# Graph convolution with residual and layer norm: the output of one node tile in each iteration of the edge loop instead of all tiles behind it

## The chip, the core and the metric

One Trainium2 chip; the program runs on one of its cores. The metric is device time in microseconds, as the median of several executions. Engines: TensorE (PE; its weight loads are PEld), VectorE (DVE), ScalarE (ACT), GpSimd (POOL), and SyncE (SP), which issues DMAs. Each has its own queue of instructions and works them off in order; semaphores join them.

## The reference

3125 nodes with 160 features (64 scalars and 32 vectors of 3), 103125 directed edges sorted by their target node. In short:

```
h_s = s @ lin1_ws * a;  h_v = v x lin1_wv * a            # per node
w1..w5 = split(silu(edge_scalars @ fc_w1) @ fc_w2)       # per edge, 224 weights
m = products of w, h[edge_src] and edge_attr             # 96 scalars, 128 vectors
agg = segment_sum(m, edge_dst) / sqrt(16)                # per node
pre = s @ sc_ws * a + agg_s @ lin2_ws * a  (vectors alike)
out = concat(silu(pre_s[:64]), sigmoid(pre_s[64:96]) * pre_v)
y = x + out;  return (y - mean(y)) / sqrt(var(y) + 1e-5) # per node
```

## The kernel before

Node features lie across in SBUF (`xa`, `xb`: channels on the partitions, 3200 node columns), edge data is read in pairs of units. A unit is 896 consecutive edges (7 tiles of 128), an iteration takes one pair of units, and there are 58 pairs. Ahead of the loop TensorE multiplies h for all nodes, ScalarE scales it and writes it to a table in DRAM, and VectorE works out from the first and last target node of each unit how many windows of 32 nodes a pair needs (`passes`; `passes_i` is read by every engine as its loop counts, released by `s_ctl`).

In an iteration GpSimd gathers the 14 tiles' rows of the table by the source index (L384), into buffers of their own; before it refills a buffer it waits until VectorE has multiplied it (`s_prod`). TensorE makes the edge MLP's hidden layer for the next iteration in two halves (L748), the edge weights (L758, `mlp_pair`), and for each of the 8 groups of tiles the sum over a window of nodes (L778, `sum_group`): the products against a selector, which VectorE makes from one-hot rows and edge attributes (L595, L608). ScalarE does the silu (L440) and copies a unit's sums out of PSUM (L475); TensorE turns them (L794, L800, `turn`) and VectorE adds them to the accumulators `acc_k` and `acc_c` (L622, `add_sums`), whose columns are all nodes. VectorE's main work is `multiply` (L569, L578), the products of edge weights and gathered rows.

Behind the loop come the 25 node tiles one after another: seven matmuls each into one of six PSUM banks (L845), sigmoid on ScalarE (L483), gate, residual and statistics on VectorE (L682 to L694). The root of the variances is taken in three batches on ScalarE (L492, with a change of its function table there and back), the reciprocal on VectorE (L700), and the normalising on GpSimd and VectorE (L269). SyncE stores the tiles in five pieces (L345, L348).

The order of the work is the order in which each engine's block is written out; nothing reorders it.

Of the kernel before, what the change touches and what calls it, by code (L numbers as in the profile page):

```python
# [34 lines left out]
I32 = mybir.dt.int32  # L35
# [11 lines left out]
WINDOW = 32  # L47
PROD = 2 * S_CH + 9 * V_CH
# [47 lines left out]
def build(nc, xa_d, xb_d, x_d, src_d, dst_tiles_d, dst_units_d, attr_d, edges_d, node_d, weights_d, out_d, n_nodes, n_edges):  # L96
# [7 lines left out]
    max_passes = math.ceil((n_nodes + 1) / WINDOW)  # L104
# [57 lines left out]
    y_all = arena[:, y_at:y_at + node_tiles * FEAT].rearrange("p (i c) -> p i c", c=FEAT)  # L162
    Y_FIRST = SLOTS
# [4 lines left out]
    small = sb("small", [P, 2 * O_S + 2 * FEAT + 2 * 6])  # L168
    eps = sb("eps", [P, 1])
    gate_sb = small[:, 0:2 * O_S].rearrange("p (s c) -> p s c", s=2)  # L170
    stage_y = small[:, 2 * O_S:2 * O_S + 2 * FEAT].rearrange("p (s c) -> p s c", s=2)
    bn = small[:, 2 * O_S + 2 * FEAT:].rearrange("p (s c) -> p s c", s=2)
    moments = sb("moments", [P, node_tiles * 2])
    std = sb("std", [P, node_tiles])
# [8 lines left out]
    out_ps = banks[0:6]  # L183
# [7 lines left out]

    NORM_SPLIT = (0, 9, node_tiles - 8, node_tiles)
# [19 lines left out]
    s_rows = sem("unit_rows_multiplied")  # L212
# [20 lines left out]
    s_xr = [sem("first_x_rows_loaded"), sem("last_x_rows_loaded")]  # L233
    s_fin = sem("output_multiplied")
    s_gate = sem("gate_ready")
    s_yv = sem("residual_ready")
    s_mom = sem("moments_ready")
    s_std = sem("std_ready")
    s_rstd = sem("reciprocal_of_std_ready")
    s_norm = sem("rows_normalised_by_gpsimd")  # L240
    s_norm_v = sem("rows_normalised_by_vector")
    s_out = sem("output_stored")

# [13 lines left out]
    STORE_SPLIT = (0, 9, node_tiles - 8, node_tiles - 4, node_tiles - 1)  # L257
    NORM_DVE = node_tiles - 6

    def batch_parts(a, b):  # L260

        if b < node_tiles:
            return [(P, a, b)]
        return [(P, a, b - 1), (last_rows, b - 1, b)]

    def normalise(eng, i):
        rows = last_rows if i == node_tiles - 1 else P
        y = y_all[0:rows, i, :]
        return eng.tensor_scalar(y, y, moments[0:rows, 2 * i:2 * i + 1], std[0:rows, i:i + 1],  # L269
                                 ALU.subtract, ALU.mult)  # L270

    with nc.Block() as block:

        @block.sync
        def _(sp):
# [29 lines left out]


# [3 lines left out]
            with sp.register("sync_iteration") as reg, sp.register("following_pair") as next_pair:  # L310

                sp.reg_mov(reg, 1)
                with sp.Fori(0, pairs) as v:
                    n = passes_of(sp, v)
                    with sp.Fori(0, n) as j:
# [6 lines left out]
                        for q in range(len(INDEX_COLS)):  # L322
# [9 lines left out]
                sp.wait_ge(s_prod, it * NG)  # L332
                sp.dma_start(y_all[:, 0:Y_FIRST, :], x_d[0:Y_FIRST * P, :].rearrange("(i p) c -> p i c", p=P))\
                  .then_inc(s_xr[0], 16)

                sp.wait_ge(s_agg, it * NG)
            full = node_tiles - 1
            sp.dma_start(y_all[:, Y_FIRST:full, :],
                         x_d[Y_FIRST * P:full * P, :].rearrange("(i p) c -> p i c", p=P)).then_inc(s_xr[1], 16)
            sp.dma_start(y_all[0:last_rows, full, :], x_d[full * P:n_nodes, :]).then_inc(s_xr[1], 16)  # L340
            for a, b in zip(STORE_SPLIT, STORE_SPLIT[1:]):
                sp.wait_ge(s_norm, min(b, NORM_DVE))
                if b > NORM_DVE:
                    sp.wait_ge(s_norm_v, b - NORM_DVE)
                sp.dma_start(out_d[a * P:b * P, :].rearrange("(i p) c -> p i c", p=P), y_all[:, a:b, :])\  # L345
                  .then_inc(s_out, 16)
# [54 lines left out]
        def _(act):  # L401
# [76 lines left out]
            for i in range(node_tiles):  # L478
                rows = last_rows if i == node_tiles - 1 else P
                act.wait_ge(s_fin, i + 1)  # L480
                if i >= 2:
                    act.wait_ge(s_yv, i - 1)
# [457 lines left out]
```

## Time and profile before

| | |
|---|---|
| median of 3 runs | 1113.28 us (1112.62 to 1113.36) |
| the profiled execution | 1113.45 us, span of its instructions 1111.7 us |
| busy: PE, DVE, ACT, POOL | 892.8 (80%), 731.7 (66%), 140.6 (13%), 801.7 us (72%) |
| mean granted TensorE clock | 0.924 |
| DMA | 105.31 MB, 95 GB/s over the span |

Busy shares are means over the whole span, which has three parts: the start up to the first gather (25 us), the loop of 58 iterations, and the output of the 25 tiles. "Issue" is idle time for which the profile shows nothing that the engine waited for.

### The profile page before, as it was taken

What the parts mean: (1) busy time and instruction counts of PE and PEld (TensorE: products, weight loads), DVE (VectorE), ACT (ScalarE), POOL (GpSimd) and SP (SyncE); (2) the same over time, 40 slices, a digit from 0 to 9 for tenths busy, and PEclk for the clock granted to TensorE, in tenths of its full rate; (3) what the DMA queues carried; (4) which work ended last, traced back from release to release, by engine and by line L of the source; (5) the groups of instructions that cost most, each with busy time, mean ns of one, the idle gap of its engine ahead of it and who ended that gap; (6) DMA issues with size and microseconds to landing.
All of it is one profiled execution on the core that took longest, in us unless ns stands there. A gap on an engine that the chain in (4) does not pass through costs nothing.

```text
span 1111.7 us, 32384 instructions
## 1 busy us (share of the span) xinstructions
PE 892.8 (80%) x10130; PEld 559.4 (50%) x10130; DVE 731.7 (66%) x1959; ACT 140.6 (13%) x314; POOL 801.7 (72%) x843
## 2 busy tenths in 40 slices
PE   8787788877878888887887778777887888778894
PEld 7354444544545444444554445444544554445594
DVE  5667666676666666666676666666666666666574
ACT  6110111101001110111011101110110111011122
POOL 5777777777777777777777777777777777777423
PEclk9889998999899998989989998998999889998997
DMA  8333334333343333334333333334334333333402
GB/s 248 84 84 99 97 86 103 83 101 85 98 101 85 101 84 100 96 87 101 85 101 84 99 100 83 100 83 100 87 98 102 83 101 84 99 99 85 113 8 72
DMA packets 109733, 105.31 MB, mean 95 GB/s; under 512 B 58002, under 2 KB 88252, under 8 KB 109724
## 3 DMA queue, kind: packets, MB, share of 16 engines
q0 software_dynamic: 38880, 66.14, 23.7%
q1 hardware_dynamic: 67164, 36.12, 12.6%
q10 hardware_dynamic: 3680, 2.94, 0.9%
q8 instruction: 5, 0.08, 0.0%
q14 instruction: 4, 0.03, 0.0%
HBM read 101.07 MB, written 4.05 MB: 95 GB/s over the span
## 4 chain that ended last, share of the span: by engine, by line
POOL 43%; issue 38%; DMA 6%; POOLq 4%; PE 4%; DVE 2%; DVEq 0%; ACT 0%; SPq 0%; ACTq 0%
POOL arena L384 42%; DMA arena<-h_table,index 5%; PE bank L845 3%; POOLq L248 2%; DVE arena L578 1%; POOL arena L269 1%; POOLq L377 1%; POOLq L392 1%; DMA index<-src_dram 0%; PE bank L735 0%; DMA acc_k<-xb_dram 0%; PE bank L737 0%; DVE arena L569 0%; POOLq L369 0%; POOLq L252 0%
## 5 line engine op out<-in xcount | busy, mean ns | idle before, releaser
L384 POOL DMA_INDIRECT arena<-h_table,index x812 | 772.5, 951 | 259.7 <-issue 240.4
L778 PE MATMUL bank<-arena,selector 128*32 128x160 f32 (+2 forms) x6496 | 380.5, 339 | 163.2 <-DVE arena L578 162.0
L778 PEld LDWEIGHTS bank<-arena,selector 128*32 128x32 f32 x6496 | 237.9, 112 | 259.0 <-DVE arena L578 224.9
L569 DVE TENSOR_TENSOR arena<-bank,arena 128x256 f32<-128x256 f32 x464 | 181.1, 390 | 258.7 <-DMA arena<-h_table,index 229.1
L578 DVE TENSOR_TENSOR arena<-bank,arena 128x288 f32<-128x288 f32 x812 | 334.5, 448 | 0.0
L758 PE MATMUL bank<-weights,hidden 64*128 64x224 f32 x1632 | 239.3, 410 | 0.0
L758 PEld LDWEIGHTS bank<-weights,hidden 64*128 64x128 f32 x1632 | 150.7, 204 | 132.4 <-issue 110.0
L748 PE MATMUL bank<-edges,weights 128*128 128x512 f32 x236 | 149.1, 719 | 37.8 <-DMA edges<-edges_dram 35.4
L440 ACT ACTIVATE hidden<-bank 128x512 f32<-128x512 f32 x118 | 64.2, 544 | 681.3 <-PE bank L748 681.3
L608 DVE TENSOR_TENSOR selector<-arena,attr 128x1024 f32<-128x1024 f32 x116 | 126.8, 1093 | 24.7 <-DVE arena L595 18.7
L595 DVE TENSOR_TENSOR arena<-iota,rel 128x256 f32<-128x256 f32 x116 | 44.9, 387 | 56.8 <-issue 56.8
L748 PEld LDWEIGHTS bank<-edges,weights 128*128 128x128 f32 x236 | 40.3, 215 | 82.4 <-issue 82.4
L800 PE MATMUL bank<-ident,arena 128*64 128x32 f32 (+1 forms) x1180 | 75.4, 226 | 0.0
L475 ACT ACTIVATE arena<-bank 128x224 f32<-128x224 f32 x116 | 41.4, 357 | 234.5 <-PE bank L778 202.5
L800 PEld LDWEIGHTS bank<-ident,arena 128*64 128x64 f32 (+1 forms) x1180 | 57.0, 131 | 21.1 <-issue 3.9
L269 POOL TENSOR_SCALAR arena<-arena,moments,std 128x160 f32<-128x160 f32 x19 | 17.4, 924 | 39.9 <-DVE std L700 39.9
L794 PE MATMUL bank<-ident,arena 128*128 128x128 f32 x118 | 41.3, 350 | 0.2 <-ACT arena L475 0.2
L622 DVE TENSOR_TENSOR acc_k<-bank,acc_k 128x128 f32 x118 | 33.5, 284 | 7.8 <-PE bank L800 7.7
L794 PEld LDWEIGHTS bank<-ident,arena 128*128 128x128 f32 x118 | 17.1, 145 | 39.0 <-issue 39.0
L845 PE MATMUL bank<-weights,acc_k 128*128 128x96 f32 (+1 forms) x200 | 30.2, 294 | 0.0
L845 PEld LDWEIGHTS bank<-weights,acc_k 128*128 128x128 f32 x200 | 26.1, 191 | 0.0
L622 DVE TENSOR_TENSOR acc_c<-bank,acc_c 128x64 f32 x118 | 25.4, 215 | 0.0
(62 smaller groups left out, 210.8 us busy)
## 6 DMA issues: line engine op xcount, KB each, us to landing
edges<-edges_dram SPq DMA_DIRECT2D x59, 256.0 KB, 2.8
arena<-h_table,index POOLq DMA_INDIRECT x812, 2.7
edges<-edges_dram SPq DMA_DIRECT2D x59, 192.0 KB
index<-src_dram SPq DMA_DIRECT2D x177, 2.0 KB
attr<-attr_dram SPq DMA_DIRECT2D x60, 28.0 KB
arena<-x_dram SPq DMA_DIRECT2D x1, 1120.0 KB, 6.1
index<-src_dram SPq DMA_DIRECT2D x59, 1.0 KB
h_table<-arena ACTq DMA_DIRECT2D x1, 880.0 KB, 5.0
```

What stands on the lines that cost most here:

```text
L384: pool.indirect_dma_start(out=gathered[0:rows, j, :], out_offset=None, in_=table, in_offset=bass.IndirectOffsetOnAxis(ap=index[g // 2][0:r ...
L440: nc.scalar.activation(hidden[:, a:b], hidden_ps[:, 0:b - a], ACT.Silu, scale=1 / math.sqrt(HID))\
L569: nc.vector.tensor_tensor(products[:, g, 0:n, AT_ES:].rearrange("p t (a c) -> p t a c", a=2)[:, :, :, 0:S_CH], wv[:, :, 0:2 * S_CH].rearra ...
L578: last = nc.vector.tensor_tensor(bass.AP(arena, products_at + (2 * g + k) * PROD, [[ARENA, P], [KIND_STEP, 3], [V_CH, 3], [1, V_CH]]), kin ...
L608: nc.vector.tensor_tensor(selector[:, a * P:(a + n) * P].rearrange("p (j k n) -> p j k n", k=COMP, n=WINDOW), hot.rearrange("p j (k n) -> ...
L622: return nc.vector.tensor_tensor(acc, ps, acc, ALU.add)
L748: nc.tensor.matmul(hidden_ps[:, 0:b - a], w_of((0, P), C_W1, P), edges[:, a:b], start=True, stop=True)\
L758: last = nc.tensor.matmul(w_ps[(2 * q + ab) % 4][:, k * W_COLS:(k + 1) * W_COLS], hidden[r, t * P:(t + 1) * P], w_of((r.start, r.stop), C_ ...
L778: last = nc.tensor.matmul(sums_ps[ab][c * WINDOW:(c + 1) * WINDOW, to:to + count * length], selector[:, j * P + c * WINDOW:j * P + (c + 1) ...
L794: nc.tensor.transpose(to[:, 0:P], sums_sb[:, u, 0:TAIL], ident[:, :])
L800: last = nc.tensor.matmul(to[r0:r0 + n * V_CH, set_at:set_at + WINDOW], rest[:, c0 * V_CH:(c0 + n) * V_CH], ident[:, k * WINDOW:(k + 1) * ...
L845: last = nc.tensor.matmul(o[:, col:col + width], sums[t], w_of((0, sums[t].shape[0]), TERM_AT[t], width), start=(t == 0), stop=(t == len(T ...
```

## The change

Each iteration makes the output of one whole node tile. VectorE computes ahead of the loop, from the units' first target nodes, which tile is finished when (`reach`, `ahead`, `first_tile`), and adds passes to the last pair if tiles are left over. 24 of the 25 tiles are made in the loop; a tile that comes more than once is written again, so the last time counts. In iteration `it`:

- ScalarE, after both window sums of this iteration are added, copies the tile's six 128-wide sums (`stage_sums`), loads the tile's input channels and, when VectorE has read the rows before, the tile's rows of x with the node attribute (`load_rows`).
- TensorE multiplies the output (`output_tile`) between the second hidden half and group 4, into a free part of bank 6, and the first `turn` of the next iteration waits until ScalarE has read it.
- ScalarE makes the gate as a tanh of half the argument (the halves are in the output weights' scales) and copies the output.
- One iteration later VectorE gates, adds the residual and takes the statistics (`gate_rows`, `statistics`, `aggregate`), and makes a first guess of the reciprocal root from the bits of the variance (`first_guess`). ScalarE refines it in three Newton steps of three instructions, with two more for the shift, normalises the rows and stores them from its own queue (`normalise`, `store_previous`).

The last tile is made behind the loop, its root by VectorE alone. The batches, the square root, the reciprocal and GpSimd's share of the normalising are gone.

```diff
@@ scalar
+            def stage_sums(it, tile):
+                act.wait_ge(s_added, it * 2 + 4)
+                act.wait_ge(s_fin, it + 1)
+                for acc, sets, c in ((acc_k, COMP, 0), (acc_c, 2, COMP)):
+                    last = nc.scalar.activation(
+                        acc_t[:, c * P:(c + sets) * P].rearrange("p (s n) -> p s n", n=P),
+                        acc[:, :].rearrange("p (s n) -> p s n", n=NN)[:, :, bass.ds(tile * P, P)], ACT.Copy)
+                last.then_inc(s_staged, 1)
+            def load_rows(it, tile):
+                act.wait_ge(s_fin, it + 1)
+                act.dma_start(xa_t[:, :], xa_d[:, bass.ds(tile * P, P)]).then_inc(s_xa_rows, 16)
+                act.wait_ge(s_yv, it + 1)
+                act.dma_start(rows_in[:, :], rows_d[bass.ds(tile * P, P), :]).then_inc(s_rows, 16)
+            def gate_of(it):
+                act.wait_ge(s_fin, it + 2)
+                act.wait_ge(s_rows, it * 16 + 32)
+                act.wait_ge(s_yv, it + 1)
+                a = rows_in[:, FEAT:FEAT + 1]
+                nc.scalar.activation(gate_sb[:, :], out_ps[:, OUT_S:OUT_S + O_S], ACT.Tanh, scale=a)
+                nc.scalar.activation(out_sb[:, :], out_ps, ACT.Copy, scale=a).then_inc(s_gate, 1)
+            def refine(it):
+                act.wait_ge(s_guess, it * GUESS_OPS + GUESS_OPS)
+                for k in range(REFINE_OPS):
...
+                    elif k % 3 == 0:
+                        ins = nc.scalar.activation(newton[:, :], rstd[:, :], ACT.Square)
...
+                    ins.then_inc(s_refined, 1)
+            def normalise(it):
+                refine(it)
+                act.wait_ge(s_refined, it * REFINE_OPS + REFINE_OPS)
+                act.wait_ge(s_out, it * 16 + 16)
+                nc.scalar.activation(normed[:, :], summed[:, :], ACT.Identity, bias=shift[:, :], scale=rstd[:, :])\
+                  .then_inc(s_norm, 1)
...
+                        silu(it + 1, 0, False)
+                        tile = tile_of(act, tile_reg, first, j)
+                        stage_sums(it, tile)
+                        load_rows(it, tile)
+                        silu(it + 1, 1, False)
+                        gate_of(it)
                         for u in (0, 1):
...
+                        normalise(it)
+                        store_previous(it, previous_reg, s_out)
...
+                it = counted(act, reg)
+                act.wait_ge(s_fin, it + 2)
...
+                normalise(it)
+                store_previous(it, previous_reg, s_final_out)
@@ vector, ahead of the loop counts
+            for k, d in enumerate(steps):
+                a, b = reach[k % 2], reach[(k + 1) % 2]
+                link(nc.vector.tensor_tensor(b[:, 0:pairs], a[:, 0:pairs], a[:, d:d + pairs], ALU.min))
@@ vector
+            def gate_rows(it):
+                dve.wait_ge(s_gate, it + 1)
+                nc.vector.scalar_tensor_tensor(out=gated[:, 0:S_CH], in0=gate_sb[:, 0:S_CH], scalar=1.0,
+                                               in1=out_sb[:, OUT_S:OUT_S + S_CH], op0=ALU.add, op1=ALU.mult)
...
+                dve.wait_ge(s_rows, it * 16 + 16)
+                dve.wait_ge(s_norm, it + 1)
+                nc.vector.tensor_tensor(summed[:, :], gated[:, :], rows_in[:, 0:FEAT], ALU.add).then_inc(s_yv, 1)
...
                         add_sums(it, 1, at_node(1))
                         move_window(v, 1, j)
+                        gate_rows(it)
                         multiply(it, 4)
+                        statistics(it)
+                        dve.wait_ge(s_stats, it + 1)
                         multiply(it, 5)
+                        aggregate()
...
                         multiply(it, 6)
+                        first_guess(it)
                         multiply(it, 7)
                         dve.reg_add(reg, reg, 1)
                 it = counted(dve, reg)
+                gate_rows(it)
                 add_sums(it, 0, at_node(0))
-                add_sums(it, 1, at_node(1), last_turned_ps)
-            for i in range(node_tiles):
...
+                statistics(it)
...
+                add_sums(it, 1, window, last_turned_ps)
+                aggregate()
+                first_guess(it)
...
+                dve.wait_ge(s_norm, it + 2)
+                for k in range(NEWTON_OPS):
+                    link(newton_step(k, r, last_moments))
@@ tensor
             def turn(it, u, last_b=False):
                 pe.wait_ge(s_copied[u], it + 1)
+                if u == 0:
+                    pe.wait_ge(s_gate, it + 1)
...
+            def output_tile(it):
+                pe.wait_ge(s_staged, it + 2)
+                pe.wait_ge(s_xa_rows, it * 16 + 16)
+                pe.wait_ge(s_out_w, 1)
+                output(out_ps, [xa_t[:, :]] + [acc_t[:, c * P:(c + 1) * P] for c in range(COMP + 2)])
...
                 hidden_half(it + 1, 1)
+                output_tile(it)
                 sum_group(it, 4)
@@ sync
-            for a, b in zip(STORE_SPLIT, STORE_SPLIT[1:]):
...
+                sp.wait_ge(s_norm, normed_last)
+                sp.dma_start(out_d[full * P:n_nodes, :], last_gated[0:last_rows, :]).then_inc(s_last_out, 16)
```

On TensorE, in the loop, around the second hidden half (bank 7, from `edges`), before: group 4 (the matmuls from `selector` into bank 4) follows it at once.

```order
L758 MATMUL bank2<-weights,hidden 128x224
L758 MATMUL bank3<-weights,hidden 128x224
L747 REGISTER_ALU
L748 MATMUL bank7<-edges,weights 128x384
L771 REGISTER_ALU
L778 MATMUL bank4<-arena,selector 32x160
L778 MATMUL bank4<-arena,selector 32x192
```

And after the change:

```order
L935 MATMUL bank2<-weights,hidden 128x224
L935 MATMUL bank3<-weights,hidden 128x224
L924 REGISTER_ALU
L925 MATMUL bank7<-edges,weights 128x384
L996 REGISTER_ALU
L997 ISA
L991 MATMUL bank6<-weights,xa_t 128x160
L991 MATMUL bank6<-weights,acc_t 128x96
L991 MATMUL bank6<-weights,acc_t 128x128
L991 MATMUL bank6<-weights,acc_t 128x160
L991 MATMUL bank6<-weights,acc_t 128x192
```

The seven output matmuls (five are shown) stand between the hidden half and group 4, and with them their waits, in the queue that also makes the next iteration's edge weights.

On ScalarE, in the loop, from the first silu (`hidden`, 512 wide) to the second (384 wide), which before followed it directly; after the change:

```order
L479 ACTIVATE hidden<-bank7 128x512
L298 ISA
L510 ISA
L510 ACTIVATE acc_t<-acc_k 128x512
L510 REGISTER_ALU
L510 ACTIVATE acc_t<-acc_c 128x256
L518 DMA xa_t<-xa_dram 128x128
L520 ISA
L520 DMA rows_in<-rows_dram 128x161
L475 REGISTER_ALU
L478 REGISTER_ALU
L479 ACTIVATE hidden<-bank7 128x384
```

Two copies and two loads with their waits have come between the two silus, all on ScalarE's queue; the load of the channels stands behind both copies.

## Rows read from the trace of the kernel before

**Rows 1.** groups of instructions: busy us, mean ns | idle before them, and what ended it

```profile
L384 POOL DMA_INDIRECT arena<-h_table,index x812 | 772.5, 951 | 259.7 <-issue 240.4 <-DMA h_table<-arena 12.6 <-DVE arena L578 5.8
...
L569 DVE TENSOR_TENSOR arena<-bank,arena 128x256 f32<-128x256 f32 x464 | 181.1, 390 | 258.7 <-DMA arena<-h_table,index 229.1 <-PE bank L778 14.8 <-PE bank L758 8.7
```

**Rows 2.** start of the program in order of time

```profile
16.65 0.22 DVE L523 TENSOR_TENSOR pair_passes<-unit_rows 128x58 f32<-128x58 f32 x1
...
16.91 0.21 DVE L524 TENSOR_REDUCE total<-pair_passes 128x1 f32<-128x58 f32 x1
...
17.39 0.15 DVE L527 CAST passes_i<-total 128x1 int32<-128x1 f32 x1
...
25.38 1.17 POOL L384 DMA_INDIRECT arena<-h_table,index  x1 [12.61 <-DMA h_table<-arena]
...
29.54 0.42 DVE L569 TENSOR_TENSOR arena<-bank,arena 128x256 f32<-128x256 f32 x1 [5.73 <-DMA arena<-h_table,index]
```

**Rows 3.** the end of the loop and of the program in order of time

```profile
1046.57 0.45 DVE L578 TENSOR_TENSOR arena<-bank,arena 128x288 f32<-128x288 f32 x1
...
1047.67 0.73 ACT L475 ACTIVATE arena<-bank 128x224 f32<-128x224 f32 x2 [4.18 <-PE bank L778]
...
1100.05 1.80 DVE L269 TENSOR_SCALAR arena<-arena,moments,std 128x160 f32<-128x160 f32 x6
...
1103.19 0.48 SPq L348 DMA_DIRECT2D out_dram<-arena  x1
```

**Rows 4.** one iteration in order of time: start us, us, what [idle before <-releaser]

```profile
503.75 0.94 POOL L384 DMA_INDIRECT arena<-h_table,index  x1 [0.31 <-issue]
...
503.82 1.22 DVE L608 TENSOR_TENSOR selector<-arena,attr 128x1024 f32<-128x1024 f32 x1 [0.32 <-DVE arena L595]
...
507.86 1.12 PE L748 MATMUL bank<-edges,weights 128*128 128x512 f32 x2 [0.74 <-DMA edges<-edges_dram]
...
512.77 0.22 DVE L622 TENSOR_TENSOR acc_c<-bank,acc_c 128x64 f32 x1
...
514.06 0.42 DVE L569 TENSOR_TENSOR arena<-bank,arena 128x256 f32<-128x256 f32 x1 [1.07 <-DMA arena<-h_table,index]
...
514.18 0.91 PE L748 MATMUL bank<-edges,weights 128*128 128x384 f32 x2
...
515.27 0.96 PE L778 MATMUL bank<-arena,selector 128*32 128x160 f32 x16 [0.18 <-DVE arena L578]
...
516.60 0.42 DVE L569 TENSOR_TENSOR arena<-bank,arena 128x256 f32<-128x256 f32 x1 [1.39 <-DMA arena<-h_table,index]
...
517.81 0.96 PE L778 MATMUL bank<-arena,selector 128*32 128x160 f32 x16 [1.58 <-DVE arena L578]
...
520.37 0.73 ACT L475 ACTIVATE arena<-bank 128x224 f32<-128x224 f32 x2 [4.67 <-PE bank L778]
...
523.76 0.96 PE L778 MATMUL bank<-arena,selector 128*32 128x160 f32 x16 [1.39 <-DVE arena L578]
...
525.32 1.48 PE L748 MATMUL bank<-edges,weights 128*128 128x512 f32 x2 [0.61 <-DMA edges<-edges_dram]
```

**Rows 5.** the chain that ended last, its longest piece behind the loop

```profile
1050.53 33.82 PE bank L845 x252
```

**Rows 6.** ScalarE groups by shape: busy us, mean ns | idle before

```profile
L440 ACT ACTIVATE hidden<-bank 128x512 f32<-128x512 f32 x59 | 35.2, 597 | 359.1 <-PE bank L748 359.0
...
L492 ACT ACTIVATE std<-moments,eps 53x1 f32<-53x1 f32 x1 | 0.3, 277 | 0.0
```

**Rows 7.** DMA issues: count, KB of each, median us to landing

```profile
edges<-edges_dram SPq DMA_DIRECT2D x59, 256.0 KB, 2.8
```

**Rows 8.** windows of 17.6 us: length, busy us of each engine, clock, DMA, GB/s

```profile
500.10:517.60 17.50, 13.19 (x166) 7.79 (x166) 11.51 (x31) 1.80 (x4) 13.26 (x14) 1.00 0.38 94
517.60:535.20 17.60, 14.46 (x166) 8.76 (x166) 11.91 (x33) 1.80 (x4) 13.30 (x15) 0.90 0.37 93
...
sum 1019.60, PE 820.80 PEld 490.92 DVE 678.29 ACT 107.41 POOL 772.44; mean PE 14.15 PEld 8.46 DVE 11.69 ACT 1.85 POOL 13.32
```

More of the change, by code:

```diff
@@ L47 @@
 WINDOW = 32
+RSQRT_START = 0x5f3759df - (1 << 22) - (1 << 31)
+GUESS_OPS = 3
+NEWTON_OPS = 9
+REFINE_OPS = 11
 PROD = 2 * S_CH + 9 * V_CH
@@ L255, in build, with first_tile_of, tile_of @@
     DIAGONALS_AT = node_tiles // 2
[L257 to L270, printed above, removed]
+    def first_tile_of(eng, v):
+        return eng.value_load(first_tile_i[0:1, bass.ds(v, 1)], min_val=0, max_val=TILE_0 + LIMIT)
+    def tile_of(eng, reg, first, j):
+        eng.reg_alu(reg, first + j, TILE_0, ALU.max)
+        eng.reg_alu(reg, reg, TILE_0 + LIMIT - 1, ALU.min)
+        eng.reg_add(reg, reg, -TILE_0)
+        return eng.snap(reg, min_val=0, max_val=LIMIT - 1)
     with nc.Block() as block:
@@ L394, in _ @@
                 gather_pair(pairs - 1, reg, EMPTY)
[L395 to L398 removed]
         @block.scalar
         def _(act):
+            act.sem_inc(s_gate, 1)
+            act.sem_inc(s_out, 16)
+            act.sem_inc(s_norm, 1)
             act.dma_start(node_attr[:, :], node_d).then_inc(s_nodes, 16)
@@ L627, in _, with first_guess @@
+            def first_guess(it):
+                for k in range(GUESS_OPS):
+                    if k == 0:
+                        dve.wait_ge(s_mom, it + 1)
+                    else:
+                        dve.wait_ge(s_guess, it * GUESS_OPS + k)
+                    newton_step(k, P, moments).then_inc(s_guess, 1)
             dve.wait_ge(s_zeroed, 3)
@@ new lines, in _ @@
+                statistics(it)
+                window = at_node(1)
+                dve.wait_ge(s_stats, it + 1)
+                add_sums(it, 1, window, last_turned_ps)
+                aggregate()
+                first_guess(it)
+                r = last_rows
+                gate, y = last_gate[0:r, :], last_gated[0:r, :]
+                dve.wait_ge(s_gate, it + 2)
+                nc.vector.scalar_tensor_tensor(out=y[:, 0:S_CH], in0=gate[:, 0:S_CH], scalar=1.0,
+                                               in1=last_out_ps[0:r, OUT_S:OUT_S + S_CH], op0=ALU.add, op1=ALU.mult)
@@ L807, in _, with output @@
             mlp_pair(0, 0)
+            def output(to, sums):
+                for t, (col, width) in enumerate(TERMS):
+                    last = nc.tensor.matmul(to[:, col:col + width], sums[t], w_of((0, P), TERM_AT[t], width),
+                                            start=(t == 0), stop=(t == len(TERMS) - 1), skip_group_check=True)
+                last.then_inc(s_fin, 1)
+            def output_tile(it):
[3 more added lines that the diff above has]
+                output(out_ps, [xa_t[:, :]] + [acc_t[:, c * P:(c + 1) * P] for c in range(COMP + 2)])
             pe.wait_ge(s_ctl, 1)
```

300 lines of the change are left out of this document (178 added, 122 removed).

## Prediction

> **What bounds the kernel now.** I read first the table of instruction groups, then one iteration of the loop in order of time, then the end of the program, and the windows last.
>
> The groups show GpSimd with 812 gathers, 951 ns each, and between them an idle time that is put down to nothing but issue: (772.5 + 259.7 - 12.6) us / 812 = 1.26 us a gather [rows 1]. There are 14 in an iteration and 58 iterations. VectorE's first multiply of a group waits for gathers for 229.1 us, 3.95 us an iteration [rows 1]. So the loop goes at GpSimd's pace: 58 iterations from the first gather at 25.38 us [rows 2] to the last multiply at 1047 us [rows 3], 17.58 us each. The order of time shows the same: the two multiplies at 514.06 and 516.60 waited for a gather, for 1.07 and 1.39 us [rows 4]. GpSimd in turn waits for VectorE only through the buffers of the iteration before. The gather that refills a buffer is issued a whole iteration after the one that filled it, and VectorE reads it within 2 to 6 us of that issue, so VectorE has more than 10 us in hand before GpSimd stops.
>
> Behind the loop the program is serial and GpSimd gathers nothing. The last multiply ends at 1047.0, the sums are copied from 1047.67 to 1048.40, and the span ends at 1111.7 [rows 3]: 64.7 us, in which 18 of the 25 tiles alone hold the chain with TensorE for 33.82 us, 1.88 us a tile [rows 5]. This stretch is what the change takes away.
>
> **The loop after the change.** The tiles are done inside the 58 iterations, one in each (24 tiles, so some are made more than once, and only the last pass over a tile is the final one). The number of iterations is set by the node ranges of the sorted edges. I worked the added steps of the change through with the data's ranges: one pass for each of the 58 pairs, and no pass added for the tiles. The question is whether each engine still fits beside 17.58 us of gathers.
>
> VectorE gets eight instructions an iteration: three for gate and residual, statistics, aggregate, three for the first guess. A 160-wide one takes 0.30 us (1.80 / 6) [rows 3], 0.39 is the mean of the 256-wide multiplies [rows 1], a one-column one 0.15 [rows 2]: 4 x 0.35 + 4 x 0.17 = 2.1 us, with the gaps between dependent ones (0.04, from 16.65 + 0.22 to 16.91 [rows 2]) some 2.3 us. They stand in front of multiplies that wait for gathers anyway, 3.95 us in all, and the largest piece (gate and residual, 1.1 us) stands ahead of the wait of 1.07 us at 514.06. Cost at nothing; if that cover were gone, VectorE would be 2.3 us later and still inside its 10 us.
>
> TensorE gets seven matmuls, 1.88 us, between the second hidden half (514.18 + 0.91 = 515.09) and the fifth group's sum (515.27) [rows 4]. They wait for ScalarE's copy of the tile's sums and for the tile's channels. The copies can start when VectorE's second add ends, 512.77 + 0.22 = 512.99 [rows 4]; they are 512 and 256 wide, 0.60 us [rows 6] and about 0.4, and only then does ScalarE issue the load of the channels. A load of 256 KB takes 2.8 us to land [rows 7]; this one is 64 KB, so 2.0 to 2.8, I take 2.5. The output matmuls then start at 512.99 + 1.05 + 2.5 = 516.5 and end at 518.4, and TensorE has stood still for 1.4 us. What follows (two sums, a block of the MLP, two short sums, another block, the first transpose) took 8.49 us, from 515.27 to the sum of group 0 at 523.76, with holes of 1.58 and 1.39 us [rows 4]. Without the holes it takes 5.5 us: 523.9. The hidden half at 525.32 had moreover waited 0.61 us for its edges [rows 4]. So the delay of 3.1 us is used up by idle time of TensorE, and from the hidden half on everything stands where it stood. VectorE's first multiplies of the next iteration need the MLP block that now ends some 2.9 us after 518.4 (three pieces of about 0.96 [rows 4]), at 521.3. They took 0.39 + 2 x 0.45 [rows 1, 3] and ended just ahead of 523.76, so they started near 522.5: 1.2 us in hand.
>
> TensorE was busy 13.2 us in an iteration at the full clock of 2.4 GHz and 14.5 us where the grant fell to 1.2 GHz for part of it (granted 1.00 and 0.90) [rows 8]. With 1.9 us that is 15.1 and 16.4 of 17.58. It fits, with little left.
>
> ScalarE had 1.85 us an iteration [rows 8]. It gets two copies, two activations for gate and output, eleven narrow steps and one to normalise, and three DMA issues of about 0.4 us. A one-column activation took 0.277 us [rows 6], so the eleven are 11 x (0.28 + 0.04) = 3.5 us. They follow the copies of the sums (520.37, then about 522) and end with the store near 527 to 528.5; then come two reads of loop counts and the first silu (0.60), before the add that starts the next staging, at 512.99 + 17.58 = 530.6. Some 1.5 us are left. In the order of instructions there is no table load inside its loop.
>
> **Start.** VectorE works out first tiles ahead of the loop counts: 19 dependent instructions and two others. 58-wide ones follow each other in 0.26 us (16.65 to 16.91 [rows 2]): about 4.8 us, so the counts come at 22.4 instead of 17.55. GpSimd's first gather waits for the table until 25.38 and VectorE's first multiply for gathers until 29.54 (idle 5.73) [rows 2]. Hidden, with 2 us to spare at GpSimd.
>
> **End.** Two tiles are left behind the loop, one half done, and their chain is long. In the trace's own time: the sums are copied at 1050.4 (1048.4 plus 2.0 of TensorE's delay). Eleven steps 3.5 and normalising 0.4: 1054.3. Only then may VectorE add the residual; with statistics and two adds of window sums 1.65: 1055.95. Last tile's matmuls 0.3 + 1.9: 1058.1. Tanh 0.45: 1058.55. The eleven steps again and normalise, 3.9: 1062.5. VectorE waits for that before its own nine Newton steps (9 x 0.19) and the last normalise: 1064.55. From the last store's issue to the end of the span it was 1111.7 - 1103.19 = 8.5 us [rows 3]: 1073.0.
>
> The sum: 1111.7 - 1073.0 = 38.7 us off the span. The profiled execution took 1113.45 us, and the median of the three runs is 1113.28; the forecast is 1113.45 - 38.7 = 1075. Its own range is 1070 to 1081: the eleven steps at 0.2 to 0.45 us stand twice in the end (-2.6 to +2.9), TensorE's delay 0 to 3, and GpSimd's pace could shift by 3 ns a gather (2.4).
>
> **A rule against it.** A gather that started at 503.75, beside a VectorE multiply with both inputs in SBUF (503.82, 1.22 us), took 0.94 us, no more than the mean [rows 1, 4]. The Trainium skill, in GPSIMD Engine Reference, section Specifications, says that GpSimd's SBUF interfaces are shared with VectorE, with contention where a VectorE instruction reads two SBUF inputs. By that rule the three instructions of gate and residual, all of this kind, would hold up the gathers. The trace does not bear it out for gathers.
>
> **Rivals.**
> 1. The ring of engines becomes the loop's bound. TensorE from the output matmuls to the second transpose of the next iteration: 1.9 + 5.5, then a sum, a hidden half, an MLP block and a transpose of about 1 us each, 11.4. VectorE's adds 0.7, ScalarE's copies 1.1, the load of the channels 2.8: 16.0 us, against 17.58. Where the slow clock falls into it, 1.3 us more (14.46 - 13.19 [rows 8]): 17.3. A load that takes 1 us longer then tips it. For: so little is left. Against: only part of the iterations has a slow stretch, and the delay of one dies out in the waits of the next. Two prices: a period up to 0.6 us longer costs up to 35 us (1081 to 1110). From 38.7 / 58 = 0.67 us on, a ring of 18.25 us, the gain is gone, and this is the slower end: with 19 us, 1075 + 58 x 1.42 = 1157.
> 2. GpSimd loses time to VectorE's instructions with two SBUF inputs: at worst 1.1 us an iteration, 64 us, 1139. The row at 503.75 speaks against it.
> 3. The end is shorter than I think, because the wait of the last tile for the normalising of the one before overlaps: 5 us less, 1068.
> 4. The change doesn't do what it says, with more iterations than 58: each costs 17.6 us. The ranges say no.
>
> **Chances.** Forecast (1070 to 1081) 0.73; ring a little too long (1081 to 1110) 0.12; ring or GpSimd far slower, or more iterations (over 1115.5) 0.08; within 0.2%, which is about what a measurement can tell, 0.02; under 1070 0.05. Range for 8 in 10: 1069 to 1097, which leaves out the far end of the second case and all of the third. Faster 0.90, same 0.02, slower 0.08.
>
> **What would show it.** Right: 58 iterations of 17.5 to 17.6 us with GpSimd's idle still put down to issue; VectorE's wait for gathers fallen by about 2.3 us an iteration; TensorE waiting about 1.4 us for the channels or copies ahead of the output matmuls; the first gather at about 25.4; 25 to 28 us from the last multiply to the end. Wrong: gathers that wait for VectorE, an iteration over 17.7 us, VectorE's adds waiting for the second transpose, or a narrow step of ScalarE over 0.5 us.

## The result, and the profile after

The changed kernel took 1075.08 us (median of four runs, 1073.80 to 1075.53), the kernel before 1113.14 beside it: a ratio of 0.9657, with a 95% interval of 0.964 to 0.9674. The forecast was 1075. Two errors with opposite signs stand behind that number: the end was forecast 4.2 us too long, the loop and its start 2.9 us too short, and the second error comes from a mechanism that the prediction had set aside.

The profiled execution took 1073.8 us, with a span of 1071.7 (before: 1111.7). Between two events, with times in us of the two traces:

| stretch | before | after | difference |
|---|---|---|---|
| start of the span to the first gather | 25.38 | 24.59 | -0.8 |
| first gather to the start of the last | 1018.73 | 1022.25 | +3.5 |
| that start to the end of the last multiply | 2.9 | 3.1 | +0.2 |
| last multiply to the end of the span | 64.7 | 21.8 | -42.9 |

The groups of the page after answer to [rows 1] (busy us, mean ns; then idle before, and what ended it):

```profile
L424 POOL DMA_INDIRECT arena<-h_table,index x812 | 775.9, 956 | 258.0 <-issue 231.7 <-DMA h_table<-arena 10.8 <-DVE arena L707 10.7
L698 DVE TENSOR_TENSOR arena<-bank,arena 128x256 f32<-128x256 f32 x464 | 180.9, 390 | 175.0 <-DMA arena<-h_table,index 167.7 <-PE bank L955 1.4 <-PE bank L935 1.1
L991 PE MATMUL bank<-weights,xa_t 128*128 128x160 f32 x116 | 30.1, 341 | 20.6 <-DMA xa_t<-xa_dram 20.5
```

There are again 812 gathers, 58 iterations of 14, and between them again the same 247 us of idle time (258.0 - 10.8 here, 259.7 - 12.6 before), most of it put down to issue. But one gather takes 956 ns instead of 951 (955.5 and 951.3), and 812 x 4.2 ns are the 3.4 us that the loop lost. VectorE's wait for gathers fell from 229.1 to 167.7 us.

One iteration in order of time, after, beside [rows 4] (start, duration, engine, line, output and inputs, idle before and its releaser):

```profile
513.92 0.28 DVE L754 TENSOR_TENSOR acc_k<-bank,acc_k 128x128 f32 x1
514.47 0.63 ACT L510 ACTIVATE acc_t<-acc_k 128x512 f32 x1 [1.98 <-DVE acc_c L754]
514.65 0.34 ACTq L518 DMA_DIRECT2D xa_t<-xa_dram  x1
...
516.75 0.54 PE L991 MATMUL bank<-weights,xa_t 128*128 128x160 f32 x2 [0.31 <-DMA xa_t<-xa_dram]
517.12 1.75 PE L991 MATMUL bank<-weights,acc_t 128*128 128x96 f32 x12
518.81 1.71 PE L955 MATMUL bank<-arena,selector 128*32 128x160 f32 x32
...
525.10 0.96 PE L955 MATMUL bank<-arena,selector 128*32 128x160 f32 x16 [0.98 <-DVE arena L707]
526.74 0.69 PE L925 MATMUL bank<-edges,weights 128*128 128x512 f32 x1 [0.68 <-DMA edges<-edges_dram]
```

TensorE waits 0.31 us for the channels, works 2.1 us on the tile, and has still 0.98 us to wait at the sum of group 0 and 0.68 us at the hidden half: the delay is used up by its own idle time. The windows of two iterations, and the mean over 58 windows, answer to [rows 8] (length; busy us of PE, PEld, DVE, ACT and POOL; clock, DMA, GB/s):

```profile
500.10:517.75 17.65, 15.24 (x184) 10.06 (x183) 12.99 (x39) 6.94 (x20) 13.39 (x15) 1.00 0.42 106
517.75:535.40 17.65, 15.04 (x182) 9.87 (x182) 13.10 (x39) 6.95 (x20) 13.38 (x15) 1.00 0.42 106
```

```profile
sum 1019.60, PE 885.47 PEld 581.95 DVE 746.94 ACT 401.35 POOL 772.99; mean PE 15.27 PEld 10.03 DVE 12.88 ACT 6.92 POOL 13.33
```

In the mean TensorE is busy 15.27 us of an iteration (14.15 before), VectorE 12.88 (11.69), ScalarE 6.92 (1.85). The granted clock is 1.00, that is 2.4 GHz, in both of the windows shown. The end, beside [rows 3]:

```profile
1049.49 0.45 DVE L707 TENSOR_TENSOR arena<-bank,arena 128x288 f32<-128x288 f32 x1
1051.13 0.73 ACT L583 ACTIVATE arena<-bank 128x224 f32<-128x224 f32 x2 [2.42 <-PE bank L955]
...
1055.96 0.32 DVE L772 TENSOR_TENSOR summed<-gated,rows_in 128x160 f32<-128x160 f32 x1 [5.69 <-ACT normed L559]
...
1057.70 0.90 PE L991 MATMUL bank<-weights,xa 128*128 128x160 f32 x2 [4.42 <-DVE acc_c L754]
...
1061.73 0.34 ACT L592 ACTIVATE last_gate<-bank,last_in 53x96 f32<-53x96 f32 x1 [5.88 <-PE bank L991]
...
1066.17 0.15 DVE L787 TENSOR_SCALAR half_var<-last_moments 53x1 f32<-53x1 f32 x1 [2.69 <-ACT normed L559]
...
1068.46 0.31 SPq L378 DMA_DIRECT2D out_dram<-last_gated  x1
```

VectorE waits 5.69 us for ScalarE's Newton steps and normalising before it may add the residual, and TensorE 4.42 us for the adds behind that. From the last store's issue to the end it is 3.2 us, where it was 8.5.

### The profile page after: what moved, and what is told of

Read it like the earlier page. It is cut to its first block, busy times and chain, and to the rows that moved or that the text cites. A ratio compares the mean times of both kernels' runs of the same rounds, so it can differ in the third digit from the quotient of the medians.

```text
span 1071.7 us, 37457 instructions
## 1 busy us (share of the span) xinstructions
PE 916.7 (86%) x10606; PEld 607.9 (57%) x10606; DVE 774.4 (72%) x2332; ACT 425.4 (40%) x1221; POOL 788.7 (74%) x832
## 3 DMA queue, kind: packets, MB, share of 16 engines
HBM read 107.77 MB, written 6.92 MB: 107 GB/s over the span
## 4 chain that ended last, share of the span: by engine, by line
POOL 38%; issue 34%; DMA 13%; DVE 7%; POOLq 4%; PE 2%; ACT 1%; DVEq 1%; SPq 0%; ACTq 0%
POOL arena L424 38%; DMA arena<-h_table,index 10%; DVE arena L707 4%; DMA index<-src_dram 2%; POOLq L285 2%; DVE arena L698 1%; PE bank L991 1%; POOLq L432 1%; DMA acc_k<-xb_dram 1%; POOLq L417 1%; PE bank L955 0%; DMA xa_t<-xa_dram 0%; POOLq L409 0%; PE bank L912 0%; POOLq L289 0%
## 5 line engine op out<-in xcount | busy, mean ns | idle before, releaser
L424 POOL DMA_INDIRECT arena<-h_table,index x812 | 775.9, 956 | 258.0 <-issue 231.7
L955 PE MATMUL bank<-arena,selector 128*32 128x160 f32 (+2 forms) x6496 | 362.7, 330 | 80.9 <-DVE arena L707 80.9
L698 DVE TENSOR_TENSOR arena<-bank,arena 128x256 f32<-128x256 f32 x464 | 180.9, 390 | 175.0 <-DMA arena<-h_table,index 167.7
L935 PE MATMUL bank<-weights,hidden 64*128 64x224 f32 x1632 | 228.9, 396 | 0.0
L925 PE MATMUL bank<-edges,weights 128*128 128x512 f32 x236 | 131.2, 640 | 35.0 <-DMA edges<-edges_dram 32.7
L991 PE MATMUL bank<-weights,acc_t 128*128 128x96 f32 (+3 forms) x696 | 101.8, 296 | 0.0
L991 PEld LDWEIGHTS bank<-weights,acc_t 128*128 128x128 f32 x696 | 92.4, 191 | 0.0
L510 ACT ACTIVATE acc_t<-acc_k 128x512 f32 x58 | 36.5, 630 | 116.1 <-DVE acc_c L754 116.1
L549 ACT ACTIVATE newton<-newton,three_halves,half_var 128x1 f32<-128x1 f32 x177 | 68.4, 386 | 5.9
L980 PEld LDWEIGHTS bank<-ident,arena 128*64 128x64 f32 (+1 forms) x1180 | 54.6, 126 | 19.8 <-issue 1.3
L533 ACT ACTIVATE gate_sb<-bank,rows_in 128x96 f32<-128x96 f32 x58 | 19.8, 341 | 115.9 <-PE bank L991 115.9
L552 ACT ACTIVATE rstd<-rstd,newton 128x1 f32<-128x1 f32 x177 | 52.1, 294 | 5.7
L991 PE MATMUL bank<-weights,xa_t 128*128 128x160 f32 x116 | 30.1, 341 | 20.6 <-DMA xa_t<-xa_dram 20.5
```

The source lines that it names most:

```text
L424: pool.indirect_dma_start(out=gathered[0:rows, j, :], out_offset=None, in_=table, in_offset=bass.IndirectOffsetOnAxis(ap=index[g // 2][0:r ...
L549: ins = nc.scalar.activation(newton[:, :], newton[:, :], ACT.Identity, bias=three_halves[:, :], scale=half_var[:, :])
L552: ins = nc.scalar.activation(rstd[:, :], rstd[:, :], ACT.Copy, scale=newton[:, :])
L698: nc.vector.tensor_tensor(products[:, g, 0:n, AT_ES:].rearrange("p t (a c) -> p t a c", a=2)[:, :, :, 0:S_CH], wv[:, :, 0:2 * S_CH].rearra ...
L925: nc.tensor.matmul(hidden_ps[:, 0:b - a], w_of((0, P), C_W1, P), edges[:, a:b], start=True, stop=True)\
L935: last = nc.tensor.matmul(w_ps[(2 * q + ab) % 4][:, k * W_COLS:(k + 1) * W_COLS], hidden[r, t * P:(t + 1) * P], w_of((r.start, r.stop), C_ ...
```

## The experiments

All ratios are to the kernel before, timed on the same chip; the changed kernel's is 0.9657.

**Is the loop at GpSimd's pace, and how near is the ring of engines?** `out_twice` makes the output matmuls twice:

```
-                for t, (col, width) in enumerate(TERMS):
+                for t, (col, width) in list(enumerate(TERMS)) * times:   # times = 2 inside the loop
```

> The seven output matmuls of an iteration are made twice, with the same result: TensorE gets 1.9 us more in each of the 58 iterations. Theory (GpSimd's gathers set the pace of 17.65 us, and the ring through TensorE, VectorE and ScalarE takes 16.0 us as worked out in the prediction): the ring becomes 17.9 us, 0.25 us longer than the gathers, so about +15 us (0 to +30) against the changed kernel's 1075. Rival (the ring already sets the pace): +1.9 x 58 = +110 us, 1185. Second rival (the ring is much shorter than 16 us): no difference.

Measured: 0.9671 (0.9655 to 0.9687), no difference. `two_gathers_less`:

```
+                            if j in (3, 9):
+                                pool.sem_inc(s_gather[j], 16)
+                                continue
```

> Two of the 14 gathers of each iteration are left out (tiles 3 and 9 read zeros, so part of the sums is left out). If GpSimd sets the pace and nothing else is near it: 2 x 1.26 us x 58 = -146 us, 929. Theory of the prediction: the ring of engines takes over at 16.0 us, so the period falls from 17.65 to 16.0 and the time by 96 us to about 980, with TensorE or ScalarE no longer waiting. Rival (the ring is already the bound): no difference, 1075.

Measured: 0.8627 (0.8612 to 0.8642), 957.2 us; that is 0.103 x 1113 = 115 us less than the changed kernel. Both say that the ring is no bound yet: with 1.9 us more the period stays at 17.6 us, and with two gathers fewer it falls to 15.61, below the 16.0 of the prediction. What kept it from falling by the whole 146 us stands mostly in one place of each iteration, shown here with GpSimd's row first and VectorE's after it:

```profile
502.79 1.58 POOL L429 DMA_INDIRECT arena<-h_table,index  x1 [0.30 <-DVE arena L712]
...
502.59 0.96 DVE L742 TENSOR_TENSOR selector<-arena,attr 128x768 f32<-128x768 f32 x1
503.46 0.42 DVE L703 TENSOR_TENSOR arena<-bank,arena 128x256 f32<-128x256 f32 x1
```

The gather began while VectorE made the selector, an instruction with both inputs in SBUF, and lasted 1.58 us: it ended at 504.37, 0.91 us behind the moment at which VectorE went on to its next instruction. The gather at this place took 1444 ns in the mean of all iterations; nine of the other eleven took 943 to 950. So GpSimd still set the pace here, and the run says only that the ring needs no more than 15.61 us.

**Do the tile's transfers lengthen the gathers?** `no_row_transfers`:

```
-                act.dma_start(rows_in[:, :], rows_d[bass.ds(tile * P, P), :]).then_inc(s_rows, 16)
+                act.sem_inc(s_rows, 16)
...
-                act.dma_start(out_d[bass.ds(tile * P, P), :], normed[:, :]).then_inc(done, 16)
+                if done is s_out:
+                    act.sem_inc(done, 16)
```

> The load of a tile's rows and the store of its output are left out of the loop (the rows of the first tile serve for all, and only the last store is made). Theory: the loop stays at GpSimd's pace, about 1075; if the gathers that became longer in the changed kernel (fifth and sixth of an iteration, 993 and 1022 ns against 945 and 959 before) are longer because of these two transfers, they fall back to about 945 to 960 and the time falls by 3 to 6 us. Rival (they are longer for another reason): no gather changes, time within 1.5 us.

Measured: 0.9655 (0.9638 to 0.9671), no difference; the sixth gather of an iteration still takes 1009 ns. The fifth fell from 993 to 956, but it is at 967 in `out_twice` too, which keeps the transfers. These two transfers are not the cause.

**Is it VectorE's instructions with two SBUF inputs?** `gate_four_times`:

```
+                for spare in spares:   # three spare buffers: the two gating instructions again, into spare
```

> The two gating instructions of an iteration are made three more times into spare buffers: six more VectorE instructions with two inputs in SBUF, about 0.3 us each, 1.8 us an iteration, no DMA more. Theory (hidden behind the gathers, which VectorE does not slow down): time within 3 us of 1075, mean gather within 3 ns of 956, VectorE's wait for gathers down by about 1.8 us an iteration (168 to 65 us). Rival (GpSimd loses the time in which VectorE reads two SBUF inputs): gathers longer, up to +1.8 x 58 = +104 us; if only the 11 ns and 63 ns of two slots come from the three instructions in place, four times as much of them, about +15 us.

Measured: 0.9726 (0.971 to 0.9742), 0.7% or 7.7 us slower, so the theory of the prediction (nothing) was wrong. The gathers took 963 ns in the mean and the loop 1028.3 us, 6.1 more than in the changed kernel. The gathers that began during one of the gating instructions, spare or not, lost 7.0 us. But not every gather beside such an instruction suffers: here one begins 0.02 us behind the start of one and takes 0.95 (the last section comes back to this).

```profile
430.55 0.27 DVE L764 SCALAR_TENSOR_TENSOR spare<-gate_sb,out_sb 128x64 f32<-128x64 f32 x1
430.75 0.28 DVE L766 SCALAR_TENSOR_TENSOR spare<-gate_sb,out_sb 128x96 f32<-128x96 f32 x1
...
430.57 0.95 POOL L425 DMA_INDIRECT arena<-h_table,index  x1 [0.30 <-issue]
```

**The root's split.** `root_on_vector` moves the Newton steps and the shift from ScalarE to VectorE:

```
-GUESS_OPS = 3
+GUESS_OPS = 10      # first guess, six Newton steps, shift, all on VectorE
...
-                refine(it)
-                act.wait_ge(s_refined, it * REFINE_OPS + REFINE_OPS)
+                act.wait_ge(s_guess, it * GUESS_OPS + GUESS_OPS)
```

> The second part of the change undone in one half: VectorE makes all Newton steps and the shift (ten instructions of one column, seven more than now), ScalarE only normalises. Theory: the loop stays at GpSimd's pace, since VectorE waits 2.9 us an iteration for gathers and the seven are about 1.3 us; the end is shorter by 3.4 us (eleven ScalarE steps ahead of the residual) and about 2 us (at the last tile), so 1069 to 1070. Rival (VectorE's waits can't take them up, since the first guess stands ahead of the last multiply of an iteration): up to 58 x 1.3 = +75 us.

Measured: 1.0014 (0.9997 to 1.0031): the whole gain of the change is gone. Seven one-column instructions on an engine that waits 2.9 us an iteration cost 40 us. The loop takes 1069.2 us. GpSimd's rows and VectorE's from one iteration:

```profile
511.24 1.75 POOL L424 DMA_INDIRECT arena<-h_table,index  x1 [0.30 <-DMA index<-src_dram]
...
517.13 1.46 POOL L424 DMA_INDIRECT arena<-h_table,index  x1 [0.30 <-issue]
...
510.95 1.22 DVE L736 TENSOR_TENSOR selector<-arena,attr 128x1024 f32<-128x1024 f32 x1 [0.32 <-PE bank L958]
512.10 0.42 DVE L697 TENSOR_TENSOR arena<-bank,arena 128x256 f32<-128x256 f32 x1
...
516.81 0.96 DVE L736 TENSOR_TENSOR selector<-arena,attr 128x768 f32<-128x768 f32 x1
517.69 0.42 DVE L697 TENSOR_TENSOR arena<-bank,arena 128x256 f32<-128x256 f32 x1
```

Both gathers began during a selector; they ended at 512.99 and 518.59, 0.82 us after the recorded end of the selector (0.89 and 0.90 us after VectorE's next instruction began, which starts a little before that end). Below, such a gather is called held. The releasers that the rows name (index, issue) explain nothing here: the idle time in front is the usual 0.30, and what grew is the gather. In the changed kernel the same selectors happen to begin just behind a gather's start, and only a short comparison hits one:

```profile
505.05 0.95 POOL L424 DMA_INDIRECT arena<-h_table,index  x1 [0.30 <-issue]
...
507.55 1.00 POOL L424 DMA_INDIRECT arena<-h_table,index  x1 [0.30 <-issue]
...
505.18 1.23 DVE L737 TENSOR_TENSOR selector<-arena,attr 128x1024 f32<-128x1024 f32 x1 [0.32 <-PE bank L955]
...
507.38 0.35 DVE L724 TENSOR_TENSOR arena<-iota,rel 128x192 f32<-128x192 f32 x1
```

Taken over all gathers of a trace but the first, the time above 946 ns (the median) sits almost wholly in gathers that began while VectorE ran an instruction with two SBUF inputs: 5.0 of 5.3 us before, 8.4 of 8.6 after, 55.5 of 55.7 in `root_on_vector`. The differences are those of the loops: 8.4 - 5.0 = 3.4 against the 3.5 us of the table, and 55.5 - 8.4 = 47.1 against 1069.2 - 1022.3 = 46.9. It takes the second SBUF input: in the changed kernel 175 gathers began well inside a `multiply`, which has one of its inputs in PSUM, and took 946 ns in the mean. Nor was it the seven narrow steps themselves: in `root_on_vector` 50 gathers began inside one of them that reads two SBUF inputs, and took 945 ns, while 49.6 of the 55.5 us belong to gathers that began in a selector.

**Is it the place, and not the root?** `vector_later` leaves ScalarE its steps and puts one instruction whose result nobody uses where the seven stood:

```
+                        nc.vector.scalar_tensor_tensor(out=spare[:, :], in0=xa[:, 0:1200], scalar=1.0, in1=xa[:, 1200:2400],
+                                                       op0=ALU.mult, op1=ALU.mult)
```

> The changed kernel with one scalar_tensor_tensor of 1200 columns (about 1.25 us, into a spare buffer) behind VectorE's first guess, where the seven root steps stood; ScalarE keeps its steps. Theory (what cost 40 us was where VectorE's selector instructions fall against the starts of the gathers, and 1.3 us of any work there shifts them alike): 1105 to 1120, with long gathers in the same two or three places of an iteration. Rival (the cost lay in the narrow steps, or in ScalarE normalising earlier): within 3 us of 1075.

Measured: 1.0164 (1.0137 to 1.0191), 1127 us: more than expected, since the unused instruction holds gathers too (here 1.46 us; ended at 508.92, 0.90 behind 508.02):

```profile
507.46 1.46 POOL L425 DMA_INDIRECT arena<-h_table,index  x1 [0.30 <-issue]
...
506.70 1.40 DVE L851 SCALAR_TENSOR_TENSOR spare<-xa 128x1200 f32<-128x1200 f32 x1
508.02 0.28 DVE L699 TENSOR_TENSOR arena<-bank,arena 128x128 f32<-128x128 f32 x1
```

So the rival (the narrow steps, or ScalarE's earlier normalising) falls: neither is in this kernel, and its loop takes 1072.0 us. It is not a test of the place alone, though. Of its 58.3 us in held gathers 35.0 belong to the unused instruction itself, and 19.8 to selectors (3.8 in the changed kernel); only the second part is the shift that the theory meant. The belief that scalar_tensor_tensor doesn't hold a gather falls too. Three more kernels rested on it, with the selector cut into four:

```
-                nc.vector.tensor_tensor(selector[...], hot[...], e, ALU.mult)
+                for k in range(COMP):
+                    last = nc.vector.scalar_tensor_tensor(out=wide[:, :, k, :], in0=hot, scalar=1.0, in1=e[:, :, k, :],
+                                                          op0=ALU.mult, op1=ALU.mult)
```

> The version with all Newton steps on VectorE (1115.9 us), in which VectorE's three kinds of tensor_tensor with both inputs in SBUF (the comparison with iota, the selector, the residual) are made by scalar_tensor_tensor; the selector takes four of them for one. Theory (a gather that starts while such a tensor_tensor runs stands still until it ends, 0.8 us an iteration there; scalar_tensor_tensor doesn't hold a gather, as beside the six of the gate): no gather over 1000 ns, all 812 at 946 ns, the loop 54 us shorter, 1060 to 1066. Rival (VectorE is late and that alone costs): no shorter, 1116 or more, since VectorE gets six instructions more.

> The version with the adds ahead at the end (1067.8 us), with the same scalar_tensor_tensor forms. Theory: the gathers' 9.4 us over 946 ns each go: 1058 to 1061. Rival (the forms make no difference, or their six instructions more cost): 1068 to 1071.

> All three: adds ahead, all Newton steps on VectorE, the scalar_tensor_tensor forms (1115.6 us without them). Theory: 56 us of gathers that stand still go: 1058 to 1062. Rival (VectorE late): 1116.

Measured: 0.9703 (0.9655 to 0.9752), 0.9692 (0.9676 to 0.9708), 0.9689 (0.9669 to 0.9709), that is 1076.0, 1076.4 and 1076.9 us, so all three forecasts were missed by 10 us and more. With the root on VectorE the cut took back 3.1 points of 100 (1.0014 to 0.9703); the version that had been good without it lost 1.0 (0.9587, below). Both follow from one reading: a gather is held to the end of the one instruction it began in, so four short pieces hold it for less than one long one, but VectorE then makes selectors for longer in all (151 us instead of 127). Gathers that began in a selector lost 12.0 us instead of 49.6 with the root on VectorE, and 11.9 instead of 6.0 without it. In `adds_first_stt` a gather that began in the last of four (VectorE's next instruction begins at 510.52) took 1.13 us:

```profile
510.30 1.13 POOL L426 DMA_INDIRECT arena<-h_table,index  x1 [0.30 <-issue]
...
509.17 1.43 DVE L742 SCALAR_TENSOR_TENSOR selector<-arena,attr 128x256 f32<-128x256 f32 x4 [0.32 <-DVE arena L726]
510.52 0.42 DVE L700 TENSOR_TENSOR arena<-bank,arena 128x256 f32<-128x256 f32 x1
```

**The end.** `before_pool_early` is the kernel before with `NORM_DVE = node_tiles - 8`.

> The kernel before, with GpSimd's normalising ended two tiles earlier (17 tiles instead of 19; VectorE takes eight of the last batch instead of six). Theory: of the 8.5 us between the last store's issue and the end of the span, about 4 us are GpSimd's own closing stretch, which ends 9.2 us after its last instruction and holds up the end; with GpSimd done earlier the end comes 3 to 4 us sooner, less 0.7 us for VectorE's two tiles: -2.5 to -3.5 us, 1110 against 1113. Rival (the 8.5 us are the store's landing and the end of the program itself): +0.7 us.

Measured: 0.9982 (0.9973 to 0.9991), 2 us less where 2.5 to 3.5 were expected; the rival's +0.7 us falls. The edit was blunt: GpSimd normalised no tile of the last batch and still waited for that batch. The waits of SyncE at the block's end (L272), before and then in this kernel:

```profile
SPq L272 <- PEq L272: 4.0, 1, 4.0
SPq L272 <- DMA out_dram<-arena: 3.8, 1, 3.8
```

```profile
SPq L272 <- DMA out_dram<-arena: 3.6, 1, 3.6
SPq L272 <- PEq L272: 2.9, 1, 2.9
```

The store lands in 3.8 us, and 4.0 more pass until the other engines are through. In the trace that is GpSimd's closing entry: it ended 9.2 us behind GpSimd's last instruction or wait, at 1111.4 before (last instruction ended at 1102.2), at 1110.7 here (wait over at 1101.4), at 1056.9 in the changed kernel (1047.7), where nobody waits for it any more. That the span ends with this entry is read from the order of the ends; the run moved it by 0.7 us.

`adds_first` reorders the end of the changed kernel:

```
+                add_sums(it, 0, at_node(0))
+                add_sums(it, 1, at_node(1), last_turned_ps)
                 gate_rows(it)
-                add_sums(it, 0, at_node(0))
...
-                dve.wait_ge(s_norm, it + 2)
                 for k in range(NEWTON_OPS):
-                    link(newton_step(k, r, last_moments))
+                    link(newton_step(k, r, last_moments, last_root))
```

> The changed kernel with its end in another order: VectorE makes both adds of window sums ahead of the gating and residual of the tile that is half done, and the last tile has buffers of its own for its root. Theory: the output matmuls of the last tile no longer wait for eleven Newton steps and a normalising of ScalarE (4.4 us of TensorE standing still, after which they ran at 1.2 GHz in 4.0 us), and VectorE's last nine steps no longer wait for ScalarE's last normalising (2.7 us): the end is 6 to 7 us shorter, 1068.5 against 1075. Rival (the chain at the end is ScalarE's two times eleven steps, whatever TensorE and VectorE do): under 2 us.

Measured: 0.9587 (0.9574 to 0.9599), 1067.76 us: 0.7 points below the changed kernel, the fastest version, and near the 1068.5 expected. From the copies of the sums (1053.16) to the end of the span (1067.4) it is 14.2 us, against 20.6 (1051.13 to 1071.7). The output matmuls began after 0.71 us of standing still instead of 4.42, yet did not run fast; the windows over them (length, then PE first; the clock is third from the end), after and then here:

```profile
1057.70:1061.70 4.00, 4.00 (x14) 3.49 (x14) 0.49 (x4) 0.00 (x0) 0.00 (x0) 0.50 0.00 0
```

```profile
1056.02:1059.81 3.79, 3.79 (x14) 3.35 (x14) 1.57 (x8) 1.66 (x5) 0.00 (x0) 0.55 0.07 22
```

The granted clock was 0.50 (1.2 GHz) and 0.55, after transposes at 1.00 in both, and TensorE took 4.0 and 3.8 us. So that part of the expectation, that the standing still just ahead was the reason, is not borne out. `both_ends` joins this with the root on VectorE:

> The last two together: all Newton steps on VectorE, the adds of window sums ahead of the residual, buffers of its own for the last tile. Theory: the last normalising ends near 1059 of the profiled time instead of 1068.4, so -9 us: 1066 against 1075, less than the sum of the two (-12), because both take away the same wait of TensorE. Rival (additive): 1063.

Measured: 1.0009 (0.9991 to 1.0027), 1115.6 us; the loop, 47 us longer than in `adds_first` (1071.5 against 1024.2), buries what the end gains.

## Why the prediction was right, and where it was wrong

- **GpSimd paces the loop, 58 iterations:** right, shown by the two experiments on the loop. The period is 17.65 us where 17.5 to 17.6 was written. (The 17.58 before is the windows' figure; the two times named beside it give 17.61.)
- **The ring of engines (first rival):** the 16.0 us were too long. The loop ran at 15.61 with two gathers fewer, at GpSimd's pace still, holds included.
- **The start:** hidden, as said. The first gather began at 24.59 us and still waited for the table.
- **The step that failed** is the one on the rule about two SBUF inputs, "The trace does not bear it out for gathers". It rested on one row, a gather at 503.75 beside a selector at 503.82 [rows 4]: this gather had begun first. The trace before held the other case as well: 46 gathers began inside such an instruction and took over 975 ns. So the second rival was the right mechanism at a small price, +3.4 us of holds, small by the luck of where VectorE's instructions fall. The new gate and residual did not cause it: the ten gathers that began in them lost 0.01 us. The change moved the comparison with iota, which was there before, onto gathers (4.5 us lost in it instead of 0.8). The other two traces of these loops agree: holds of 6.4 us in `before_pool_early` and 10.5 in `adds_first`, loops of 1020.1 and 1024.2. The rival's bound of 1.1 us an iteration was no exaggeration: 1.3 us of VectorE work more cost 0.8 us an iteration. What the Trainium skill says in GPSIMD Engine Reference, section Specifications, the runs bear out. The Trainium skill's page SBUF — State Buffer, section SBUF: two separate sides, has the form of it: an exclusive lock, in which whichever of a VectorE instruction with two SBUF inputs and a GpSimd operation that reads SBUF starts first has the shared ports for the whole instruction, and the other is blocked. The 0.95 beside 505.18 and the 1.75 beside 510.95 agree with that for a gather that waits. The other way round the runs show less than a whole instruction: the selector at 505.18, behind a gather, took its usual 1.23 us, and in the rows of the last section VectorE loses 0.07 us at most.
- **VectorE's relief** was to be 2.3 us an iteration; it was (229.1 - 167.7) / 58 = 1.06. Its busy time rose by 1.2 us (12.88 - 11.69), not by 2.3: the eight rows of an iteration last 1.77 us together, not 2.1, and where one starts before the one ahead of it ends, the sum of durations counted that stretch twice.
- **TensorE's delay:** used up where it was said. The load of the channels is issued beside the first copy (514.65), not behind both as the order of instructions had suggested, and TensorE's matmuls wait 0.35 us for them (20.5 / 58) instead of 1.4.
- **ScalarE's eleven steps:** 3.5 us, as said (505.27 to 508.73), from unlike forms: 0.20, 0.39 and 0.29 us.
- **The end:** 21.8 us from the last multiply, where 26.0 was the sum. TensorE's delay hardly reached it (the sums were copied 1.9 us behind the last multiply, not 3.4: -1.5), the output matmuls ran at 1.2 GHz (4.0 us for 2.2, +1.8), and the stretch behind the last store was 3.2 and not 8.5 (-5.3); the small steps between add 0.8. That last term was mis-sized because 8.5 us were read as one thing; 4.0 were GpSimd's closing entry, which goes with GpSimd's part in the end, and SyncE waited 2.5 us for the last store instead of 3.8.
- **Sum:** the end 4.2 us too long, the loop and its start 2.9 us too early (the table's -0.8, +3.5 and +0.2). They cancelled to 1.3 us, by luck.

What stays open: why the last output matmuls run at the lower clock after 0.71 us of idle time, and why the one-column instructions with two SBUF inputs hold no gather.

## What to carry to other kernels

An engine that waits often is not free: before work is put on VectorE beside GpSimd's gathers, look at which of its instructions read two SBUF inputs, how long the longest is, and whether the new work moves them onto the start of a gather. Where a row seems to refute contention, look for a second row in which the order of the two starts is the other way round. A stretch behind the last store should be taken apart by engine before it is carried over into a sum.

## What the runs showed that was not expected

A gather that begins while VectorE runs a wide tensor_tensor or scalar_tensor_tensor with both inputs in SBUF (selector, comparison, the unused instruction) ends 0.82 us behind the recorded end of that instruction (1325 gathers over 1000 ns in 14 traces, nine in ten between 814 and 822 ns), against 0.946 us in all for a free one. One that begins first is not lengthened: during 232 gathers of the changed kernel such an instruction began, and they took 945 ns in the mean.

Which of the two goes first is decided a little ahead of the recorded start of the gather. In `vector_later` nine gathers began up to 0.027 us behind the start of the unused instruction; they took 0.94 to 0.95 us, and VectorE's instruction took 1.44 to 1.47 us instead of 1.40. All 57 that began 0.039 us or more behind its start were held. One of the nine, the gather first:

```profile
859.17 0.94 POOL L425 DMA_INDIRECT arena<-h_table,index  x1 [0.30 <-issue]
...
859.15 1.46 DVE L851 SCALAR_TENSOR_TENSOR spare<-xa 128x1200 f32<-128x1200 f32 x1
```

GpSimd's closing entry ends 9.2 us behind its last instruction or wait, in three kernels.
